# Token phase of a hybrid convolution-attention kernel: first-layer products in fours, two normalisations on GpSimd, two buffers of the ffn sum

## The diff under test

The first-layer weights and q are laid out four times, at rows 0, 32, 64 and 96, and the first-layer products are issued in fours, one four ahead, across the border of two groups too. h has eight buffers in place of four. Normalisations 2 and 3 (the subtraction of the mean and the product with 1/sd) move from DVE to GpSimd; DVE still makes the statistics and the reciprocal. The buffer z2 of the sum exists twice. The transposes of the ffn's first half move into the same group, behind unit 18. Some operations in the set-up are put in another order: the statistics of the first group no longer wait for the loaded weights.

```diff
+    WAYS = 4
-    SPAN = TILE + ROWS
+    SPAN = (WAYS - 1) * TILE + ROWS
...
-        z2, u_sb = sb("z2", [128, TILES, D]), sb("u_sb", [128, TILES, D])
+        z2, u_sb = two(sb, "z2", [128, TILES, D]), sb("u_sb", [128, TILES, D])
-        h_sb = [sb(f"h_sb{i}", [128, 512]) for i in range(4)]
+        h_sb = [sb(f"h_sb{i}", [128, 512]) for i in range(2 * WAYS)]
...
         def _(pool):
+            def scaled(n, g, p, dst):
+                pool.wait_ge(post_chain, NPOST * g + 2 * (n - 1))
+                pool.tensor_tensor(gate[:, :], rstd[0:1, n, 0:1], rstd[0:1, n, 0:1], ALU.add)
+                for r in range(TILES):
+                    last = pool.tensor_scalar(dst[:, r, :], z2[p][:, r, :], mv[:, n, r, 0:1], rstd[:, n, r:r + 1], ALU.subtract, ALU.mult)
+                return last
+
-            def scale2(g):
+            def scale2(p, g):
+                scaled(2, g, p, z2[p]).then_inc(z2_norm, 1)
                 pool.wait_ge(z2_norm, g + 1)
-                pool.tensor_tensor(z2[:, :, :], z2[:, :, :], rows[2], ALU.mult).then_inc(z2_scaled, 1)
+                pool.tensor_tensor(z2[p][:, :, :], z2[p][:, :, :], rows[2], ALU.mult).then_inc(z2_scaled, 1)
...
+            def normal(p, g, warm):
+                if warm:
+                    pool.wait_ge(u_stored, 16 * g)
+                scaled(3, g, p, u_sb).then_inc(u_done, 1)
...
         def _(pe):
-            def hidden(p, g, u, warm):
-                if u == 0:
+            def hidden(p, g, j, warm):
+                if j == 0:
                     pe.wait_ge(qt_done, g + 1)
-                if warm or u >= 4:
-                    pe.wait_ge(*rectified(g, u - 4))
-                at = slice(TILE * (u % 2), TILE * (u % 2) + ROWS)
-                pe.matmul(ps_h[u % 4][:, :], w1t[at, u % CHUNKS, :], q_t[p][at, (u // CHUNKS) * 512:(u // CHUNKS + 1) * 512], start=True, stop=True).then_inc(h_ready, 1)
+                for k in range(WAYS):
+                    u = WAYS * j + k
+                    if warm or j:
+                        pe.wait_ge(*rectified(g, u - WAYS))
+                    at = slice(TILE * k, TILE * k + ROWS)
+                    pe.matmul(ps_h[k][:, :], w1t[at, u % CHUNKS, :], q_t[p][at, (u // CHUNKS) * 512:(u // CHUNKS + 1) * 512], start=True, stop=True).then_inc(h_ready, 1)
...
-                for u in range(2):
-                    hidden(p, g, u, warm)
-                for u in range(UNITS):
-                    if u % 2 == 0 and u + 2 < UNITS:
-                        hidden(p, g, u + 2, warm)
-                        hidden(p, g, u + 3, warm)
-                    second(g, u, warm)
-                    if behind and u in (2, 5):
-                        turn_o(g - 1, u // 5, True)
-                    if ahead and u == 28:
-                        turn_q(g + 1, True)
+                for j in range(UNITS // WAYS):
+                    if j + 1 < UNITS // WAYS:
+                        hidden(p, g, j + 1, warm)
+                    elif ahead:
+                        hidden(1 - p, g + 1, 0, True)
+                    for u in range(WAYS * j, WAYS * j + WAYS):
+                        second(g, u, warm)
+                        if behind and u == 2:
+                            turn_o(g - 1, 1, True)
+                        if u == 18:
+                            turn_o(g, 0, warm)
+                        if ahead and u == 25:
+                            turn_q(g + 1, True)
...
         def _(act):
-                if warm or u >= 4:
-                    act.wait_ge(h_used, UNITS * g + u - 3)
-                nc.scalar.activation(h_sb[u % 4][:, :], ps_h[u % 4][:, :], ACT.Relu).then_inc(h_act, 1)
+                if warm or u >= 2 * WAYS:
+                    act.wait_ge(h_used, UNITS * g + u - 2 * WAYS + 1)
+                nc.scalar.activation(h_sb[u % (2 * WAYS)][:, :], ps_h[u % WAYS][:, :], ACT.Relu).then_inc(h_act, 1)
...
-                    if u == 2 and behind:
+                    if u == 3 and behind:
...
-                    if u == 18:
+                    if u == 19:
                         o_out(g, 0, warm)
...
-                    if behind and u == 27:
+                    if behind and u == 28:
                         root(3, g - 1)
-                    if ahead and u == 30:
+                    if ahead and u == 31:
                         q_out(1 - p, g + 1)
...
         def _(dve):
-            def post_b(g, link):
-                normalise(2, g, z2, z2, link).then_inc(z2_norm, 1)
+            def post_b(g, link):
+                dve.wait_ge(sd_ready[2], g + 1)
+                link(dve.reciprocal(rstd[:, 2, :], sd[:, 2, :]))
...
-            def post_d(g, link, warm):
-                if warm:
-                    dve.wait_ge(u_stored, 16 * g)
-                normalise(3, g, z2, u_sb, link).then_inc(u_done, 1)
+            def post_d(g, link):
+                dve.wait_ge(sd_ready[3], g + 1)
+                link(dve.reciprocal(rstd[:, 3, :], sd[:, 3, :]))
...
             first, n_first = chain(pre_chain, 0, NPRE)
+            link0(dve.memset(eps[:, :], EPS))
             pre_a(0, 0, 0, first)
+            dve.wait_ge(loaded, 16 * NLOAD)
...
```

More of the change, by code:

```diff
@@ L547, in token_phase @@
         eps = sb("eps", [128, 1])
-        pause = sb("t_pause", [1, 4])
+        pause, gate = sb("t_pause", [1, 4]), sb("t_gate", [1, 1])
         x_in, x1 = two(sb, "x_in", [128, TILES, D]), two(sb, "x1", [128, TILES, D])
@@ L578, in token_phase @@
         NLOAD = 5 + 4 + 2
+        NPRE, NPOST = 23, 4
         x_v = x_d.rearrange("(g p r) d -> g p r d", p=128, r=TILES)
@@ L605, in residual, with store @@
                 sp.dma_start(res[:, :, :], grp(x_v, g)).then_inc(res_loaded, 16)
-            def store(g):
+            def store(p, g):
                 sp.wait_ge(sum_done, g + 1)
-                sp.dma_start(grp(s_v, g), z2[:, :, :]).then_inc(sum_stored, 16)
+                sp.dma_start(grp(s_v, g), z2[p][:, :, :]).then_inc(sum_stored, 16)
                 sp.wait_ge(u_done, g + 1)
@@ L628, in _ @@
                     load(i + 1 + p, 1 - p, 2 * i + p + 3, True)
-                    store(2 * i + p)
+                    store(p, 2 * i + p)
                     residual(2 * i + p + 1, True)
@@ L632, in _ @@
             for g in range(STEPS - 4, STEPS):
-                store(g)
+                store(g % 2, g)
                 if g + 1 < STEPS:
@@ L643, in residual @@
                 pool.tensor_tensor(res[:, :, :], res[:, :, :], rows[3], ALU.add).then_inc(res_done, 1)
-            def scale2(g):
+            def scaled(n, g, p, dst):
[6 more added lines that the diff above has]
+                scaled(2, g, p, z2[p]).then_inc(z2_norm, 1)
                 pool.wait_ge(z2_norm, g + 1)
-                pool.tensor_tensor(z2[:, :, :], z2[:, :, :], rows[2], ALU.mult).then_inc(z2_scaled, 1)
+                pool.tensor_tensor(z2[p][:, :, :], z2[p][:, :, :], rows[2], ALU.mult).then_inc(z2_scaled, 1)
                 pool.wait_ge(z2_scaled, g + 1)
                 pool.wait_ge(res_done, g + 1)
-                pool.tensor_tensor(z2[:, :, :], z2[:, :, :], res[:, :, :], ALU.add).then_inc(sum_done, 1)
+                pool.tensor_tensor(z2[p][:, :, :], z2[p][:, :, :], res[:, :, :], ALU.add).then_inc(sum_done, 1)
+            def normal(p, g, warm):
+                if warm:
+                    pool.wait_ge(u_stored, 16 * g)
+                scaled(3, g, p, u_sb).then_inc(u_done, 1)
             pool.wait_ge(loaded, 16 * NLOAD)
             residual(0)
-            with pool.Fori(0, STEPS - 1) as g:
-                scale2(g)
+            for g in range(2):
+                scale2(g, g)
+                normal(g, g, g > 0)
                 residual(g + 1)
-            scale2(STEPS - 1)
+            with pool.Fori(1, STEPS // 2 - 1) as i:
+                for p in range(2):
+                    scale2(p, 2 * i + p)
+                    normal(p, 2 * i + p, True)
+                    residual(2 * i + p + 1)
+            for g in range(STEPS - 2, STEPS):
+                scale2(g % 2, g)
+                normal(g % 2, g, True)
+                if g + 1 < STEPS:
+                    residual(g + 1)
         @block.tensor
@@ L696, in second @@
                     pe.wait_ge(o_done, 2 * g + h - 1)
-                pe.matmul(ps_o[h][:, :], w2t[:, c, :], h_sb[u % 4][:, :], start=(c == 0), stop=(c == CHUNKS - 1)).then_inc(h_used, 1)
+                pe.matmul(ps_o[h][:, :], w2t[:, c, :], h_sb[u % (2 * WAYS)][:, :], start=(c == 0), stop=(c == CHUNKS - 1)).then_inc(h_used, 1)
             def turn_o(g, h, warm):
@@ L707, in step @@
             def step(p, g, ahead=True, behind=True, warm=True):
-                for u in range(2):
-                    hidden(p, g, u, warm)
-                for u in range(UNITS):
-                    if u % 2 == 0 and u + 2 < UNITS:
-                        hidden(p, g, u + 2, warm)
-                        hidden(p, g, u + 3, warm)
-                    second(g, u, warm)
```

(85 more changed lines are left out.)

## The computation

```python
def _quantum_attn(x, theta):
    B, S, E = x.shape
    a = x.reshape(B, S, NUM_HEADS, N_QUBITS) + theta          # 16 heads of 8
    cp = jnp.cumprod(jnp.cos(a), axis=-1)
    out = jnp.concatenate([cp[..., -1:], cp[..., 1:]], axis=-1)
    return out.reshape(B, S, E)

def _quantum_ffn(x, phi):
    return jnp.cos(phi) * jnp.cos(x[..., :N_QUBITS])

attn = _quantum_attn(x, theta_attn)
x1 = _layernorm(x + attn, gamma1, beta1)
q = _quantum_ffn(x1, phi_ffn)
h = jax.nn.relu(jnp.einsum('bsq,fq->bsf', q, w1) + b1)        # 8 -> 2048
ffn = jnp.einsum('bsf,ef->bse', h, w2) + b2                   # 2048 -> 128
return _layernorm(x1 + ffn, gamma2, beta2)
...
t = _to_tokens(x)
t = t + _L1_attn_ref(_ln_t(t), ...)
t = t + _L1_ffn_ref(_ln_t(t), ...)                            # the spectral layer reads _ln_t(t)
```

## Where the time went without the edit

| | before |
|---|---|
| median of 3 runs | 2745.0 us (2736.93 to 2746.13) |
| profiled execution | 2743.54 us, span 2741.8 us |
| PE busy | 2408.7 us, 88% |
| DVE busy | 1770.1 us, 65% |
| ACT busy | 1655.9 us, 60% |
| GpSimd busy | 456.0 us, 17% |
| mean granted TensorE clock | 0.938 |

### Its profile

How to read it: one execution, slowest core, us unless ns; L and a number is a source line. 1 busy time by engine, 2 the same in 40 slices (tenths; PEclk the granted TensorE clock), 3 DMA queues, 4 the chain that set the end, 5 groups by cost and what they waited for, 6 DMA issues and landing times. The chain is left out here.

```text
span 2741.8 us, 93584 instructions
## 1 busy us (share of the span) xinstructions
PE 2408.7 (88%) x37584; PEld 1488.3 (54%) x37584; DVE 1770.1 (65%) x5444; ACT 1655.9 (60%) x3262; POOL 456.0 (17%) x458
## 2 busy tenths in 40 slices
PE   4889899898739999999976879999999999999955
PEld 3666666666513333333322227777777777777731
DVE  3666666666556888888842237777777776777722
ACT  3777777777536666666641226666666666666610
POOL 4122221111001121212221001111111111111100
PEclk8999999999959999999995789999999999999976
DMA  5322232222210111111118872334343333333369
GB/s 110 98 79 80 76 89 71 64 70 72 64 46 33 39 61 55 62 58 43 46 54 180 232 181 79 103 97 107 97 107 97 104 99 98 102 98 107 90 200 338
DMA packets 349358, 266.40 MB, mean 97 GB/s; under 512 B 102898, under 2 KB 312435, under 8 KB 347315
## 3 DMA queue, kind: packets, MB, share of 16 engines
q1 hardware_dynamic: 337362, 235.46, 30.8%
q0 software_dynamic: 2880, 16.78, 2.6%
q10 hardware_dynamic: 8704, 8.39, 0.9%
HBM read 147.50 MB, written 113.11 MB: 95 GB/s over the span
## 5 line engine op out<-in xcount | busy, mean ns | idle before, releaser
L1523 DVE COPY wf<-ps_w 128x512 f32<-128x512 f32 x1024 | 659.0, 686 | 272.0 <-PE ps_w L1417 266.8
L1488 ACT COPY wf<-ps_w 128x512 f32<-128x512 f32 x1024 | 572.3, 592 | 333.5 <-PE ps_w L1414 333.4
L1434 PE MATMUL ps_y<-wf,u_w 128*32 128x128 f32 x16384 | 554.1, 276 | 0.2 <-issue 0.2
L697 PE MATMUL ps_f<-h_sb,w2t 128*128 128x512 f32 x1024 | 513.1, 621 | 20.1 <-ACT h_sb L763 20.1
L1434 PEld LDWEIGHTS ps_y<-wf,u_w 128*32 128x32 f32 x16384 | 417.8, 110 | 54.2 <-issue 1.2
L763 ACT ACTIVATE h_sb<-ps_h 128x512 f32<-128x512 f32 x512 | 278.7, 594 | 157.4 <-PE ps_h L690 157.4
L1414 PE MATMUL ps_w<-v_w,mst 54*128 54x128 bf16 x4096 | 331.2, 219 | 6.9 <-ACT wf L1488 1.3
L1417 PE MATMUL ps_w<-v_w,mst 51*128 51x128 bf16 x4096 | 331.2, 219 | 0.0
L407 ACT ACTIVATE a_prob<-a_neg,a_nmax 128x308 f32<-128x308 f32 x512 | 285.5, 558 | 63.6 <-DVE a_nmax L460 63.5
L1414 PEld LDWEIGHTS ps_w<-v_w,mst 54*128 54x128 bf16 x4096 | 230.5, 95 | 142.2 <-ACT wf L1488 96.0
L401 ACT COPY a_prob_t<-a_ps_t 128x384 f32<-128x384 f32 x512 | 241.4, 472 | 94.6 <-PE a_ps_t L325 94.6
(11 more groups left out here) (206 smaller groups left out, 3010.9 us busy)
## 6 DMA issues: line engine op xcount, KB each, us to landing
prod_d<-y_sb SPq DMA_DIRECT2D x128, 256.0 KB, 2.2
sig_d<-spec SPq DMA_DIRECT2D x16, 1024.0 KB, 11.1
a_sig<-sig_d SPq DMA_DIRECT2D x64, 256.0 KB, 3.4
y_t<-prod_d SPq DMA_DIRECT2D x256, 64.0 KB, 2.8
inv_d<-g_sb SPq DMA_DIRECT2D x128, 128.0 KB, 2.8
g_in<-inv_d SPq DMA_DIRECT2D x16, 1024.0 KB, 7.4
a_v_win<-v_d SPq DMA_DIRECT2D x256, 55.0 KB
a_x_tok<-in_x POOLq DMA_DIRECT2D x32, 256.0 KB, 4.0
```

The costliest lines, as they stand in the source:

```text
L697: pe.matmul(ps_o[h][:, :], w2t[:, c, :], h_sb[u % 4][:, :], start=(c == 0), stop=(c == CHUNKS - 1)).then_inc(h_used, 1)
L1434: mm = pe.matmul(ps_y[q][32 * j:32 * j + 32, (s % 4) * 128:(s % 4 + 1) * 128], by, wf[u % 2][:, col:col + 2, :], start=(c == 0), stop=(c = ...
L1488: nc.scalar.copy(wf[u % 2][:, 0:128, EG * g:EG * g + EG], bank(n, 0)[:, :].rearrange("p (e c) -> p c e", e=EG)).then_inc(p_copied, 1)
L1523: dve.tensor_copy(wf[u % 2][:, 128:256, EG * g:EG * g + EG], bank(n, 1)[:, :].rearrange("p (e c) -> p c e", e=EG)).then_inc(q_copied, 1)
```

## Timing with the edit

The edit cost 3.6% of the run time.

| | before | after |
|---|---|---|
| median | 2745.6 us (4 runs) | 2843.9 us (4 runs, 2840.3 to 2845.1) |
| ratio after / before | | 1.036 (95% interval 1.034 to 1.039) |
| profiled execution's span | 2741.8 us | 2841.9 us |
| PE busy | 2408.7 us | 2434.2 us |
| DVE busy | 1770.1 us | 1758.1 us |

The kernel became 98 us slower.

What follows compares the result with a forecast made beforehand. The prediction took PE as the token phase's bound: 30 us saved by the fours (16 x 1.9), plus 5 for set-up, minus 3 at the end and some 5 for waits: 27 us off 2745.0, so 2718 us, range 2690 to 2744.

Steps and rivals of the forecast that it cites:

- The step that failed: Token phase: normalisations move from DVE to GpSimd, GpSimd rising to some 18 us in 40; neither on the path, except some 3 us.
- The saving of the fours: First-layer products, token phase: fours cut 5.1 us a group to 2.6 to 4.0 us, saving 1.1 to 2.5 us.
- 5 us for waits: PE's waits in the token phase: 1.5 to 2 us a group, slightly more than before, taking some 5 us off the gain.
- The price of a GpSimd operation: Per-tile operations moved from DVE to GpSimd, 16 a group, estimated at 0.5 us each.
- The tail: Token phase's end: the moved normalisations lie on the path there and cost some 3 us.
- The set-up: Start of the token phase: the reordered set-up should give back about 5 us, which no row prices.
- The rival: Token phase: fours' ACT bursts expose 2.5 us more wait a group, or four tiles don't stream together; 2760 us; slower 0.10.
- ACT's burst: ACT per four, token phase: 0.4 + 4 x 0.59 us, plus 1.28 us with a table load: 4.1 us against PE's 4.2.

## Looking back

### Why the prediction was wrong

The prediction was 2718 us, 27 us faster; measured were 2843.9 us, 98 us slower, outside its range.

**The main cause is the work moved to GpSimd.** With the two normalisations put back on DVE and all else of the change kept, the kernel took 2731.0 us against 2843.9; with them alone moved to GpSimd, in the kernel before, with pairs and two sum buffers, it took 2845.8. GpSimd's 128x1024 operations with two tensor inputs stop DVE for their whole length: where two of them, of 2.34 us each, fall on DVE's eight per-tile operations, these take 6.76 us, alone 2.14. With GpSimd's sixteen new operations run on a buffer that nobody reads, the kernel took 2788.1 us, 57 us more than without them, although no engine waits for their result. That half of the 113 us is delay by occupation of GpSimd alone: the new operations push the two older ones onto DVE's chain. Of the other half, by the traces, 30 us lie in the 16 groups, where GpSimd's residual addition (3.38 us) falls on DVE's preparation of the first sine, which was seen and not tested; the rest is the tail and the kernel's last stage. The Trainium skill, page "SBUF — State Buffer", section "Who interferes with whom", says that whichever of DVE (with two inputs in SBUF, or in a mode that uses both of its port pairs) and GpSimd issues first holds a shared pair of ports for the whole instruction and the other fully blocks. For the 128x1024 operations the rows agree, with 6.76 us = 2.14 + 2 x 2.34 us to within 0.1. For GpSimd's 128x128 subtract and multiply they do not: beside these, DVE's eight operations took 2.26 us in place of 2.14, so DVE did not stand for even one of them (0.78 us each), and here the measurement decides.

**The step that failed** is that moving the normalisations costs nothing because neither GpSimd nor DVE "is on the path": it put the move at nothing but 3 us at the phase's end, with GpSimd's busy time (some 18 us of 40) as the measure. GpSimd indeed stayed at 22 us of 40 at most. But DVE prepares the arguments of two sines that stand at fixed places in ACT's order, among the ReLUs that PE waits for. A delay of 4 us on DVE became a wait of 4.73 us on ACT and of 3.99 us on PE. Before, PE's waits for the ReLU came to 20.1 us in the phase; after, to 74.3. Moving only the two sines two units later in ACT's order, GpSimd unchanged, gave 2790.5 us: 53 us came back, though PE's idle time in the groups stayed (75.5 us, 76.4 before that move) and 62.1 us of it was now a wait for q itself. What came back was the speed of its products.

**The clock was left out of the sum.** After waits of 2 us and more in the changed kernel PE's next products ran at the lower level: eight second-layer records took 6.70 us in place of 3.70. The granted clock of the 16 groups fell from 0.99 to 0.89. In one group of 43.9 us the two waits are 4.5 us and the slow stretches behind them 4.3 us, so in this kernel the clock nearly doubled the price of the waits. That factor is not general: with pairs and the normalisations on GpSimd, 58 us more of idle time came with 22 us more of busy time. The Trainium skill, page "TensorE: Matmul & The Clock Gate", section "What's actually happening", calls the lower rate the default that activity lifts; the slow products behind these waits agree.

**The saving of the fours** was sized at 1.1 to 2.5 us a group and the stream shows the upper end: four products hold the second layer back by 0.32 us, as a pair did, so 16 x 0.32 becomes 8 x 0.32 us, 2.6 us a group or 41 us in all. With the normalisations on DVE only 10 us of that arrived in the 16 groups (605.5 us in place of 615.6, in the fastest of ten runs): PE's busy time fell by 23 us, its idle time rose by 13. An estimate from these figures: of the 41 us, 18 went to products at the lower clock. There PE's waits for the ReLU were 28.8 us in the middle 560 us of the phase, 19.9 before, and the mean clock 0.97. The sum had 5 us for waits and nothing for the clock. The prediction's "1.5 to 2 us" of waits a group was right for that kernel (28.8 us in some 15 groups is 1.9 us), but a single wait of 1.64 us was followed by 5.08 us of products that take 3.70.

**The price of a GpSimd operation** was an estimate of 0.5 us; it measured 0.78, DVE's 0.34. **The tail** was put at 3 us and grew by 10.2: the two normalisations in it take 6.20 us each on GpSimd in place of 2.14 on DVE, which is 8.1 us more, and GpSimd's residual addition of 2.34 us now stands in it too. **The set-up** was a guess of 5 us that no row priced; the loop began 4.6 us earlier. **The rival** that the prediction named, "the fours make ACT's bursts expose more wait", had the right place of the wait and the wrong cause, and at 2760 us a price much too small: with pairs the loss is the same. **Small slips** in the sums changed nothing: the groups before took 38.5 us and not 38.2, ACT's burst adds up to 4.0 us and not 4.1, and the rival's 2.5 us of wait less the 1.9 us saved is 0.6 us a group and not 1.

**Not settled:** the kernel's last stage, bound by DMA and untouched, took 110.5 us in place of 94.6. It took 109 to 111 us in the three traces in which GpSimd makes the normalised values, and 93 to 95 us in the three in which DVE does, the one with idle GpSimd work included. One trace of each kernel cannot tell a rule from chance here, and no mechanism was tested. So some 16 us of the loss have no cause that is shown, beyond that they came with the moved normalisations.

### What to carry to other kernels

Before moving work to an engine that looks idle, ask which of its operations will run beside which of the other engine's, and which it will push to a later time, not how much time it has left: here work that nobody reads cost 57 us because it put two old operations of 2.34 us onto the chain that feeds the next group. An engine with a fixed order passes every late argument on to all that stands behind it, so follow each wait in that order to the engine that sets the end. On PE look at the products behind a wait as well as at the wait: in a group of the changed kernel they cost 4.3 us behind 4.5 us of waits, with pairs 22 us behind 58 us over the phase. And when several changes are made at once, measure them apart: the move of the normalisations, with its second buffer, lost 104 us, and all the rest together gained 11.

### What the runs showed of the hardware

- GpSimd's 128x1024 operations with two tensor inputs stopped DVE's per-tile subtract and multiply (eight 6.76 us in place of 2.14), its 128x1024 operation with one tensor input in the preparation of the first sine (2.73 in place of 0.69) and those of two tensor inputs (3.38 in place of 1.22). The other way round DVE's operations with two tensor inputs stopped GpSimd: a one-element GpSimd operation that takes 0.18 us took 1.23 us when a DVE operation with two tensor inputs (1.22 us) had just begun.
- GpSimd's 128x128 subtract and multiply with two per-partition scalars did not stop DVE's own of the same kind: DVE's eight took 2.26 us beside them and 2.14 alone.
- DVE's statistics felt nothing: eight operations took 1.65 us from 1124.97 us on, with GpSimd's tile operations starting at the same time and running 6.2 us.
- GpSimd's subtract and multiply with two per-partition scalars took 0.78 us for 128x128 in f32, 2.3 times DVE's 0.34 us, while its 128x1024 addition of two tensors took 2.35 us against DVE's 1.22.
- Four products on four row tiles took 0.40 us from the first start to the last end, two took 0.39.
